# Eight-core attention and expert kernel: order of the first statistics, Q and K products spread over tiles, a 64-slot tile split over K, gathered rows transposed by DMA

## What was changed

Four things. (1) VectorE computes the statistics of the first x tiles before it prepares the router weights, ScalarE's and SyncE's orders at the start are shifted a little, and two transposes run one tile earlier. (2) The 16 products of Q and K of four token tiles are done four at a time with the next four tiles, the last 16 after the loop. (3) The 64-slot tile of the routed down projection is computed as two sums over half of K each, into rows 0 to 63 and 64 to 127 of the bank; ScalarE copies the upper half to SBUF and VectorE adds it in a second operation. (4) The gathered tiles are transposed by eight DMA transposes of 128x128 each, issued by ScalarE, instead of TensorE transposes and ScalarE copies; a gather waits for the transposes of the tile two before it.

```diff
@@ -196,6 +196,7 @@
+    yhalf = part(e3, 0, [512], F32)
@@ -269,13 +270,14 @@
+    half_act, half_vec = signal("half_act"), signal("half_vec")
-    xs_mm, xs_act = signal("xs_mm"), signal("xs_act")
+    xs_in = [signal("xs_in0"), signal("xs_in1")]
@@ -497,7 +499,10 @@
         transposes(1)
         transposes(2)
         for nt in range(NT):
-            if 2 <= nt < NT - 1:
+            if nt == 3:
+                transposes(3)
+                transposes(4)
+            elif 3 < nt < NT - 1:
                 transposes(nt + 1)
             first_v(nt)
             if nt == NT - 1:
@@ -505,10 +510,12 @@
                 for td in range(8):
                     mm = last_v(pb[NT % 3], 0, td)
                 mm.then_inc(v_mm.sem, v_mm.tick(NT))
-            if nt % 4 == 3:
-                for kind in ("q", "k"):
-                    for i in range(8):
-                        fill((kind, 0, nt // 4), i, i == 7)
+            if nt >= 4:
+                for i in range(4 * (nt % 2), 4 * (nt % 2) + 4):
+                    fill((("q", "k")[nt % 4 // 2], 0, nt // 4 - 1), i, i == 7)
+        for kind in ("q", "k"):
+            for i in range(8):
+                fill((kind, 0, 3), i, i == 7)
 
         for G in range(NDS):
             scores(G)
@@ -605,27 +612,19 @@
                                start=False, stop=(f == 15))
             mm.then_inc(d_mm.sem, d_mm.tick(m))
 
-        def gathered_transposes(t):
-            pe.wait_ge(nat_in[t % 2].sem, 16 * (t // 2 + 1))
-            if t >= 2:
-                pe.wait_ge(xs_act.sem, xs_act.at(t - 2))
-            else:
-                pe.wait_ge(g_act.sem, g_act.at(62 + t))
-            tile = pb[1 + t % 2].bitcast(BF16)
-            for td in range(8):
-                mm = pe.transpose(tile[:, 128 * td:128 * (td + 1)], nat[t % 2][:, 128 * td:128 * (td + 1)], ident[:])
-            mm.then_inc(xs_mm.sem, xs_mm.tick(t))
-
         def routed_up(n):
             f, cols = rn(n)
             width = cols.stop - cols.start
             pe.wait_ge(sel_vec.sem, sel_vec.at(n))
             wts = sel[n % 4].rearrange("p (a t c) -> p a t c", a=2, t=8)
             if n == 0:
-                pe.wait_ge(xs_act.sem, xs_act.at(NTS - 1))
+                for i in range(2):
+                    pe.wait_ge(xs_in[i].sem, 128 * len(range(i, NTS, 2)))
                 pe.wait_ge(d_vec.sem, d_vec.at(28))
             elif n == 1:
                 pe.wait_ge(d_vec.sem, d_vec.at(30))
+            elif n < 4:
+                pe.wait_ge(g_act.sem, g_act.at(60 + n))
             elif n >= 4:
                 pe.wait_ge(rg_act.sem, rg_act.at(n - 4))
             for td in range(8):
@@ -657,11 +656,17 @@
                     pe.wait_ge(ru_vec.sem, ru_vec.at(15 * NG + d))
                 pe.wait_ge(dsel_act.sem, dsel_act.at(d))
                 pe.wait_ge(dsel_vec.sem, dsel_vec.at(d))
-            n = tile_rows(t)
             bank = pb[DB[j % 4]]
-            for f in range(16):
-                mm = pe.matmul(bank[0:n, :], hr[f][:, 128 * t:128 * t + n], down_weights(d, f),
-                               start=(f == 0), stop=(f == 15))
+            if t == NTS - 1:
+                for f in range(8):
+                    pe.matmul(bank[0:64, :], hr[f][:, 128 * t:128 * t + 64], down_weights(d, f),
+                              start=(f == 0), stop=(f == 7))
+                    mm = pe.matmul(bank[64:128, :], hr[f + 8][:, 128 * t:128 * t + 64], down_weights(d, f + 8),
+                                   start=(f == 0), stop=(f == 7))
+            else:
+                for f in range(16):
+                    mm = pe.matmul(bank[:], hr[f][:, 128 * t:128 * t + 128], down_weights(d, f),
+                                   start=(f == 0), stop=(f == 15))
             mm.then_inc(rd_mm.sem, rd_mm.tick(j))
 
         for k in range(64):
@@ -678,8 +683,6 @@
                 row0_transposes()
         for m in range(32):
             down(m)
-            if 3 <= m < 3 + NTS:
-                gathered_transposes(m - 3)
         for n in range(16 * NG):
             routed_up(n)
         for j in range(NJ):
@@ -824,36 +827,32 @@
             v_evac(nt, 0, pb[nt % 3]).then_inc(v_vec.sem, v_vec.tick(nt))
 
         def first_qk_evac(nt):
-            if nt % 4 == 3:
-                fill_evac(("q", 0, nt // 4))
-                fill_evac(("k", 0, nt // 4))
-
-        router_weights()
+            if nt >= 4 and nt % 2 == 1:
+                fill_evac((("q", "k")[nt % 4 // 2], 0, nt // 4 - 1))
+
+        stats(0)
         v.wait_ge(ident_in.sem, 16)
         v.tensor_copy(ident[:], identf).then_inc(set_vec.sem, set_vec.tick("ident"))
-        stats(0)
         shift(0)
         stats(1)
         shift(1)
+        router_weights()
         stats(2)
         shift(2)
         stats(3)
+        shift(3)
         for nt in range(1, NT):
-            if nt == 1:
-                first_v_evac(0)
-                shift(3)
-                stats(4)
-            elif nt + 2 < NT:
-                first_v_evac(nt - 1)
+            first_v_evac(nt - 1)
+            if 2 <= nt < NT - 2:
                 shift(nt + 2)
-            else:
-                first_v_evac(nt - 1)
-            if 2 <= nt < NT - 3:
+            if nt < NT - 3:
                 stats(nt + 3)
             first_qk_evac(nt - 1)
         first_v_evac(NT - 1)
         first_v_evac(NT)
         first_qk_evac(NT - 1)
+        fill_evac(("q", 0, 3))
+        fill_evac(("k", 0, 3))
         v.tensor_copy(padi, cst[:, 41:75]).then_inc(set_vec.sem, set_vec.tick("padi"))
 
         v.wait_ge(ln_mm.sem, ln_mm.at("rt", NT - 1))
@@ -1032,8 +1031,17 @@
             if j >= NY:
                 v.wait_ge(y_out[j % NY].sem, 16 * (j // NY))
             n = tile_rows(t)
-            v.scalar_tensor_tensor(out=yout[j % NY][0:n, :], in0=pb[DB[j % 4]][0:n, :],
-                                   scalar=slt[0:n, t, 1:2].bitcast(F32), in1=zrow[j % NZ][0:n, :],
+            first = v.scalar_tensor_tensor(out=yout[j % NY][0:n, :], in0=pb[DB[j % 4]][0:n, :],
+                                           scalar=slt[0:n, t, 1:2].bitcast(F32), in1=zrow[j % NZ][0:n, :],
+                                           op0=ALU.mult, op1=ALU.add)
+            if t < NTS - 1:
+                first.then_inc(rd_vec.sem, rd_vec.tick(j))
+                return
+            first.then_inc(half_vec.sem, half_vec.tick(j))
+            v.wait_ge(half_vec.sem, half_vec.at(j))
+            v.wait_ge(half_act.sem, half_act.at(j))
+            v.scalar_tensor_tensor(out=yout[j % NY][0:n, :], in0=yhalf[0:n, :],
+                                   scalar=slt[0:n, t, 1:2].bitcast(F32), in1=yout[j % NY][0:n, :],
                                    op0=ALU.mult, op1=ALU.add).then_inc(rd_vec.sem, rd_vec.tick(j))
 
         def down_select(d):
@@ -1113,21 +1121,22 @@
         rstd(1)
         apply(1)
         xnt_evac(0)
+        rstd(2)
         xnt_evac(1)
-        rstd(2)
         apply(2)
         rstd(3)
         xnt_evac(2)
         apply(3)
         rstd(4)
+        xnt_evac(3)
         apply(4)
         rstd(5)
-        for nt in range(3, NT):
+        for nt in range(4, NT):
+            if nt + 1 < NT:
+                apply(nt + 1)
             xnt_evac(nt)
             if nt + 2 < NT:
-                apply(nt + 2)
-            if nt + 3 < NT:
-                rstd(nt + 3)
+                rstd(nt + 2)
 
         def turned(c):
             cc = c % 8
@@ -1174,10 +1183,10 @@
                 turned(NDS - 1)
             s.activation(hT[:, f, 512 * n:512 * (n + 1)], pb[GB[k % 4]][:], AF.Silu).then_inc(g_act.sem, g_act.tick(k))
         for t in range(NTS):
-            s.wait_ge(xs_mm.sem, xs_mm.at(t))
-            tile = pb[1 + t % 2].bitcast(BF16).rearrange("p (t c) -> p t c", t=8)
-            s.copy(xs7[:, :, 128 * t:128 * (t + 1)], tile[:, 0:7, :])
-            s.copy(xsl[:, 128 * t:128 * (t + 1)], tile[:, 7, :]).then_inc(xs_act.sem, xs_act.tick(t))
+            s.wait_ge(nat_in[t % 2].sem, 16 * (t // 2 + 1))
+            for td in range(8):
+                s.dma_start(out=xs(td, 128 * t, 128 * t + 128), in_=nat[t % 2][:, 128 * td:128 * td + 128],
+                            transpose=True).then_inc(xs_in[t % 2].sem, 16)
         s.wait_ge(slot_vec.sem, slot_vec.at("gsel"))
 
         pick = [s.value_load(gsel[0:1, g:g + 1]).with_bounds(min_val=0, max_val=2048) for g in range(NG)]
@@ -1203,8 +1212,20 @@
                 rg_act.sem, rg_act.tick(n))
             if n == LAST_N - 8:
                 down_select(0)
+
+        def upper_half(j):
+            s.wait_ge(rd_mm.sem, rd_mm.at(j))
+            if j == NTS - 1:
+                s.wait_ge(dsel_vec.sem, dsel_vec.at(NG - 1))
+            else:
+                s.wait_ge(rd_vec.sem, rd_vec.at(NTS - 1))
+            s.copy(yhalf[0:64, :], pb[DB[j % 4]][64:128, :]).then_inc(half_act.sem, half_act.tick(j))
+
         for d in range(1, 2 * NG):
+            if d == NG + 1:
+                upper_half(NTS - 1)
```

(5 more changed lines are left out.)

## What the kernel has to compute

```python
# x: (8, 2048, 1024); 16 heads of 64; window 128 plus the first token; 2 experts of width 2048
xn = layernorm(x)
Q, K, V = xn @ Wq.T + bq, xn @ Wk.T + bk, xn @ Wv.T + bv
attn = softmax(where(mask, Q @ K.T / 8, -1e9)) @ V @ Wo.T + bo

logits = xn @ W_router
hard = one_hot(argmax(logits + router_bias))          # each token goes to one expert
w = where(hard > 0.5, hard + scores - scores, 0)
routed = sum_e w[e] * ((silu(xn @ Wg[e]) * (xn @ Wu[e])) @ Wd[e])
shared = (silu(xn @ Sg) * (xn @ Su)) @ Sd
out = x + attn + routed + shared
```

## Where the time went without the edit

| | |
|---|---|
| median of 3 runs | 1035.92 us (1035.55 to 1038.31) |
| the profiled execution's own time | 1033.46 us |
| its span, slowest core | 1031.9 us (cores 1025.4 to 1031.9) |
| TensorE (PE) busy | 987.7 us, 96% of the span |
| VectorE (DVE) busy | 430.6 us, 42% |
| ScalarE (ACT) busy | 270.3 us, 26% |
| GpSimd (POOL) busy | 298.8 us, 29% |
| chain that ended last | PE 91%, DVE 3%, issue 2% |

### One profiled run, no edit

The page is one execution under the profiler, slowest core; times in us unless marked ns, Lnnn a source line. Parts: engine busy times, 40 slices in busy tenths (PEclk is TensorE's granted clock), DMA queues, the critical chain, the costliest instruction groups (busy, mean ns, idle before and its releaser), DMA issues.

```text
span 1031.9 us, 18989 instructions; the slowest of 8 cores (1025.4 to 1031.9 us)
## 1 busy us (share of the span) xinstructions
PE 987.7 (96%) x6835; PEld 501.4 (49%) x6835; DVE 430.6 (42%) x842; ACT 270.3 (26%) x508; POOL 298.8 (29%) x348
## 2 busy tenths in 40 slices
PE   2899999999999999999999999999999999999894
PEld 1454555555544444444454544455565565544342
DVE  3756566666643212121111111245455454646542
ACT  3753443455521111111021200012221222412110
POOL 3134545565402111000234422121000000075551
PEclk9999999999999999999999999999999999999998
DMA  9592111142049652450345464256667643199331
GB/s 261 153 229 52 23 22 23 23 63 43 2 76 159 46 49 41 69 96 1 108 133 147 138 146 125 82 92 140 103 118 123 102 66 60 21 202 234 115 133 51
DMA packets 33721, 99.81 MB, mean 97 GB/s; under 512 B 7360, under 2 KB 7648, under 8 KB 30944
## 3 DMA queue, kind: packets, MB, share of 16 engines
q0 software_dynamic: 16256, 66.38, 35.7%
q1 hardware_dynamic: 16944, 32.06, 9.9%
q10 hardware_dynamic: 432, 0.16, 0.1%
HBM read 123.45 MB, written 21.27 MB: 140 GB/s over the span
## 4 chain that ended last, share of the span: by engine, by line
PE 91%; DVE 3%; issue 2%; ACT 1%; another core or an unknown queue 1%; DMA 1%; DVEq 0%; POOL 0%; ACTq 0%; POOLq 0%
PE pb L632 11%; PE pb L642 11%; PE pb L568 11%; PE pb L604 11%; PE pb L380 10%; PE pb L579 9%; PE pb L663 9%; PE pb L601 5%; PE pb L389 3%; PE pb L348 2%; PE pb L437 2%; PE pb L452 2%; PE pb L395 1%; PE pb L491 1%; DVE xr L1051 1%
## 5 line engine op out<-in xcount | busy, mean ns | idle before, releaser
L380 PE MATMUL pb<-xr,e2gu 128*128 128x512 bf16 x512 | 126.5, 379 | 0.0
L568 PE MATMUL pb<-xr,e2gu 128*128 128x512 bf16 x512 | 120.3, 379 | 1.1 <-ACT e3a L1146 0.9
L663 PE MATMUL pb<-xr,hT 128*128 128x512 bf16 (+1 forms) x450 | 103.3, 382 | 5.4 <-DVE xr L1051 5.4
L579 PE MATMUL pb<-xr,e2gu 128*128 128x512 bf16 x448 | 105.8, 379 | 0.0
L1202 ACT ACTIVATE hT<-pb 128x512 bf16<-128x512 f32 (+3 forms) x105 | 44.2, 422 | 231.7 <-PE pb L632 231.7
L974 DVE TENSOR_TENSOR hT<-hT,pb 128x512 bf16<-128x512 bf16 x56 | 38.5, 687 | 144.0 <-PE pb L579 141.2
L1152 ACT ACTIVATE misc<-pb 128x512 bf16<-128x512 f32 (+1 forms) x128 | 68.2, 584 | 109.8 <-PE pb L437 109.8
L1026 DVE TENSOR_TENSOR hT<-hT,pb 128x512 bf16<-128x512 bf16 (+3 forms) x105 | 48.9, 466 | 107.1 <-PE pb L642 100.8
L1280 POOL TENSOR_TENSOR misc<-misc 128x512 bf16<-128x512 bf16 x64 | 72.5, 1134 | 71.6 <-ACT misc L1152 71.0
L981 DVE TENSOR_TENSOR misc<-pb,misc 128x512 f32<-128x512 f32 x32 | 22.1, 692 | 149.9 <-PE pb L604 144.5
L1175 ACT ACTIVATE hT<-pb 128x512 bf16<-128x512 f32 x64 | 38.2, 598 | 167.0 <-PE pb L568 167.0
(11 more groups left out here) (210 smaller groups left out, 1391.8 us busy)
## 6 DMA issues: line engine op xcount, KB each, us to landing
e2gu<-GUs POOLq DMA_DIRECT2D x16, 512.0 KB, 9.5
misc<-x SPq DMA_DIRECT2D x32, 256.0 KB, 3.0
z<-misc SPq DMA_DIRECT2D x32, 256.0 KB, 2.6
e<-GUr POOLq DMA_DIRECT2D x8, 1024.0 KB, 9.1
e2gu<-GUr POOLq DMA_DIRECT2D x8, 1024.0 KB
hT<-x SPq DMA_DIRECT2D x10, 512.0 KB, 5.6
e2gu<-Wqk POOLq DMA_DIRECT2D x8, 512.0 KB, 5.2
e3a<-Dr POOLq DMA_DIRECT2D x8, 512.0 KB, 11.3
```

What stands on the lines that cost most here:

```text
L380: mm = pe.matmul(bank[:], wqk[it % 2][:, 0 if kind == "q" else 1, i, :], xnT[:, i, 512 * n:512 * (n + 1)], start=(i == 0), stop=(i == 7))
L568: mm = pe.matmul(pb[GB[k % 4]][:], gu[f % 4][:, 0, td, :], xnT[:, td, 512 * n:512 * (n + 1)], start=(td == 0), stop=(td == 7))
L579: mm = pe.matmul(pb[UB[k % 4]][:], gu[f % 4][:, 1, td, :], xnT[:, td, 512 * n:512 * (n + 1)], start=(td == 0), stop=(td == 7))
L663: mm = pe.matmul(bank[0:n, :], hr[f][:, 128 * t:128 * t + n], down_weights(d, f), start=(f == 0), stop=(f == 15))
```

## Expected

TensorE, busy for 96% of the span, was taken to bound the kernel. Savings of 7.6 + 2 + 2.5 + 0.8 = 12.9 us, with 1 us left for new waits, gave 1024 us, range 1017 to 1037 us.

## Timing with the edit

The kernel now needs 3.9% more time.

The changed kernel takes 1077.47 us (median of 4 runs) against 1037.12 us for the kernel before on the same chips (median of 4 runs). The ratio is 1.0389, with a 95% interval of 1.0366 to 1.0411: about 40 us slower. The forecast was 1024 us, range 1017 to 1037 us, so it missed in size and in direction.

The account below looks back on a forecast made before the run.

Parts of the forecast that it names:

- the price of a DMA transpose: Shared down projection, gathered tiles: eight DMA transposes at 0.45 us each, 3.6 us, fit into 5.18 us and stay hidden.
- the other side: Shared down projection: at 0.9 us per DMA transpose TensorE stalls 27 us, kernel about 1057 us; slower given 0.24.
- what leaves TensorE: Shared down projection: taking the 17 transposed gathered tiles off TensorE, 0.45 us each, saves 7.6 us.
- the start: Kernel start: statistics before router operations, third tile's rstd before an evacuation, save 2 us before the first V product.
- Q and K four products at a time: Q and K products: four to a tile cover the transposed tile's evacuation, saving about 2.5 of 3.4 us of TensorE waits.
- the 64-slot tile: Routed down projection: two halves side by side take 1.8 us less; nothing gained at first occurrence, 0.8 us at last.

## Review

### Why the prediction was wrong

**The main cause.** In the changed kernel the gathered tokens are transposed by 136 DMA transposes on ScalarE's queue, and each holds that queue for 1.236 us (median in the trace). Eight make a tile, so a gathered tile takes 10.1 us in a typical turn and 10.7 us on average, while TensorE needs 5.18 us for the output tile beside it. GpSimd, which issues the next gather, must wait for the transposes of the tile two before (15 waits, 111.6 us in all), and the residual additions stand behind that wait. VectorE cannot evacuate without them, and TensorE waits 39.3 us, and its work takes 18 us longer, with a granted clock of 0.83 to 0.86 over 110 us. The 32 output tiles take 223.2 us from their start to the routed stage, where they took 173.4 us. The kernel went from 1037.12 to 1077.47 us. With this part alone in the kernel before the time was 1081.72 us, and with this part alone undone in the changed one 1029.12 us (the kernel before on that chip: 1034.68 us), so the other parts together cost nothing.

**The step that failed: the price of a DMA transpose, put at that of a plain DMA.** The forecast took the 0.45 us that a plain DMA needed to issue, found that eight of them, 3.6 us, fit into TensorE's 5.18 us for an output tile, and assumed that the transposes stay hidden: they stood in its sum at nothing. The measured price is 1.236 us, 2.7 times as much, and eight of them do not fit. The limit was plain to work out beforehand: to stay below 5.18 us a tile, a transpose may cost 0.65 us at most. The nearest row was below the limit by only a third, and it was a row of another kind of instruction.

The forecast named the right mechanism for the other side (ScalarE's queue, GpSimd held back, TensorE stalled) with a price of 0.9 us and 1057 us as its time, and gave slower a chance of only 0.24. Its formula for the stall, 17 tiles times what a tile's transposes exceed 5.63 us (an output tile with a gathered tile transposed beside it in the kernel before), gives 17 x (10.1 - 5.63) = 76 us with the measured price, where the stage lost 49.8 us. It is too much since only the first 15 tiles' transposes hold a gather back, and TensorE, which may run four output tiles ahead of the additions (it has four banks), did 22 output tiles in that time. The addition behind the last gather began at 652.65 us and let TensorE start its 23rd output tile, `down(22)`, at 654.86 us, 167.2 us after the first one; 22 tiles need 114 us at 5.18 us each, so 53 us were lost up to there, and the last ten tiles added 4 us.

The Trainium skill, "DMA: Bandwidth & Descriptors", section "Rules for kernel authors", says to coalesce many small transfers, since under 64 KB one pays mostly overhead. A 128x128 bf16 block is 32 KB, and this case agrees as far as it goes: the queue was held 1.236 us for each, while by our estimate the packets of one took 0.17 us of the 16 DMA engines' time (2.2% of the span of 1074.5 us, over 136). No run joined blocks into a larger transfer.

**Right: what leaves TensorE.** The forecast took 7.6 us off TensorE for the 17 tiles it no longer transposes. With half the DMA transposes left out (the other blocks of each tile stay old data), so that nothing stalled, the stage took 165.7 us against 173.4 us: 7.7 us. That gain exists, but in the changed kernel it is buried under the stall.

**Near in sum, by luck in its parts: the start.** First statistics ahead of the router weights, and Q and K four products at a time, were put at 2 + 2.5 = 4.5 us. With TensorE's transposes put back the down projection started 5.5 us earlier than before, on the average of eight cores. But 3.7 us of this were won ahead of the first V product (on average it started at 22.0 us before and at 18.3 us now), where the forecast had 2 us, and only 1.8 us behind it, where it had 2.5 us: the two misses nearly cancel. VectorE's first statistics started at 7.56 us, when x had landed, instead of 10.24 us. TensorE's three waits for the evacuation of a transposed tile (3.4 us) shrank to 0.4 us, but a new wait of 2.5 us, which had not been foreseen, came in: the transposes of tile 3 now run directly ahead of those of tile 4 instead of one tile earlier, and ScalarE normalizes tile 4 only after it has copied tile 3.

**Right: the 64-slot tile.** The forecast was that its two halves of K run side by side in half the time, that this gains nothing at the tile's first occurrence and 0.8 us at its last. The halves do run side by side. The pairs from the timeline of the changed kernel, first occurrence and what follows it:

```profile
996.44 0.40 PE L662 MATMUL pb<-xr,hT 128*64 128x512 bf16 x1
996.44 0.40 PE L664 MATMUL pb<-xr,hT 128*64 128x512 bf16 x1
996.61 3.35 DVE L1059 COPY xr<-e2gu 128x6144 bf16 x1 [2.17 <-issue]
...
1000.11 3.40 PE L668 MATMUL pb<-xr,hT 128*128 128x512 bf16 x15 [1.76 <-issue]
```

Each pair starts together, and the tile is done 1.9 us after its start instead of 3.6 us. But the next tile needs the weight copy that lasts until 999.96 us, and starts 3.67 us after the 64-slot tile, as before (949.55 to 953.23 us, 3.68 us). Nothing is gained there, as forecast. At the end of the kernel:

```profile
1058.60 0.40 PE L662 MATMUL pb<-xr,hT 128*64 128x512 bf16 x1
...
1060.66 0.58 ACT L1222 COPY e3a<-pb 64x512 f32<-64x512 f32 x1 [6.85 <-PE pb L664]
1060.76 0.74 DVE L1034 SCALAR_TENSOR_TENSOR e<-pb,slt,misc 64x512 f32<-64x512 f32 x1 [1.10 <-PE pb L664]
...
1061.68 0.74 DVE L1043 SCALAR_TENSOR_TENSOR e<-e3a,slt,e 64x512 f32<-64x512 f32 x1 [0.17 <-DVE e L1034]
1063.21 0.92 POOL L1361 DMA_INDIRECT out<-e,row  x1 [1.31 <-DVE e L1043]
```

From the last tile's first product to the last store 4.61 us pass, where core 5 of the kernel before needs 5.43 us (1009.42 to 1014.85 us): 0.8 us, the forecast figure. The two are single cores of two executions, so a difference this small is a reading, not a test.

**What the cause is made of.** With the gathers spread over all 32 output tiles the kernel took 1.6% more than before (interval 0.8 to 2.4%) instead of 3.9%. TensorE then did its 32 tiles in 166 us without a wait, beside the same 136 transposes, and waited 30.6 us once, for the last of them. So of the 57 us by which the stage of the changed kernel is longer than TensorE's bare 165.8 us, some 27 us came from GpSimd's order, in which the additions stand behind the gather's wait, and some 31 us from the length of the queue: 136 transposes took 190 us there, against 166 us, and began 5 us after the first output tile. TensorE's granted clock was 1.00 beside them as long as it did not wait, so the lower clock of the changed kernel came with the waits. With 68 transposes instead of 136 the kernel took 1018.49 us (one run), and TensorE had no wait in the stage. What the hardware does during the 1.236 us was not tested, nor whether one instruction for a larger block would be cheaper for each block.

### What to carry to other kernels

Before work moves from a full engine to an idle queue, work out the price for one item at which it no longer fits, and put it beside the nearest row. When no row shows that kind of instruction and the limit is within two or three times the nearest one, the price is open, and the risk deserves an even chance. Look also at what stands behind the new wait in each engine's order: here one late gather held back additions that had nothing to do with it, and spreading the gathers alone took back 27 us of the stage. Splitting a product with only 64 output rows into two sums over K that run side by side works, but it pays only where the next tile is not already waiting for something else.

### What was not expected of the hardware

- A DMA transpose of a 128x128 bf16 block from SBUF to SBUF held ScalarE's queue for 1.24 to 1.27 us in the median in the four kernels that use it (single ones 1.09 to 3.39 us), whether 68 or 136 were issued. A plain load from the same queue took 0.45 us to issue.
- Each brought 160 packets (22,192 - 432 = 21,760 for 136), and the ordinary transfers beside them were little slower in the median: the x loads of the down projection landed in 3.7 us, against 3.0 us before. The longest took 11.4 us, against 9.0 us; whether the transposes did that was not tested.
- While TensorE waited 1.5 to 5.4 us in each 10 us, its granted clock was 0.86 and then 0.83 (540 to 590 and 590 to 650 us), a mean of the levels 2.4 and 1.2 GHz: the first products after a wait took up to 634 ns instead of 379 ns. With no waits it stayed at 1.00, beside 68 transposes and, with the gathers spread, beside all 136.
